# One tile in 64 of the last layer's pass fetched by SyncE, row by row, instead of gathered by GpSimd

**Profiler page.** How to read it: one execution, slowest core, us unless ns; L and a number is a source line. 1 busy time by engine, 2 the same in 40 slices (tenths; PEclk the granted TensorE clock), 3 DMA queues, 4 the chain that set the end, 5 groups by cost and what they waited for, 6 DMA issues and landing times. The chain is left out here.

```text
span 8489.4 us, 161448 instructions
## 1 busy us (share of the span) xinstructions
PE 5188.5 (61%) x38193; PEld 3764.9 (44%) x38194; DVE 4807.6 (57%) x21264; ACT 4209.0 (50%) x11642; POOL 4962.5 (58%) x5713
## 2 busy tenths in 40 slices
PE   4666666666654444444444448997566666666664
PEld 3565555555552222222222226885344444444443
DVE  5555555555545555555555558996555555555556
ACT  3555454455524343433343348994455555555554
POOL 5555555555535555555555547994555656666663
PEclk7888788888866666666666668998676677666666
DMA  4333333233334444444444446885222222222221
GB/s 115 92 87 87 86 87 86 79 87 87 87 84 130 128 128 128 128 127 126 127 130 128 129 125 212 268 268 210 59 62 61 63 61 63 63 63 63 63 63 42
DMA packets 672779, 908.53 MB, mean 107 GB/s; under 512 B 141174, under 2 KB 429928, under 8 KB 672441
## 3 DMA queue, kind: packets, MB, share of 16 engines
q1 hardware_dynamic: 502366, 605.50, 22.8%
q0 software_dynamic: 168944, 301.30, 14.6%
q10 hardware_dynamic: 1357, 0.47, 0.0%
HBM read 696.57 MB, written 210.28 MB: 107 GB/s over the span
## 5 line engine op out<-in xcount | busy, mean ns | idle before, releaser
L781 POOL DMA_INDIRECT rows<-src_rows,idx_slots x1563 | 1497.6, 958 | 1177.7 <-DVE pre L1489 622.8
L781 POOL DMA_INDIRECT rows<-rel_rows,idx_slots x1563 | 1491.4, 954 | 1027.6 <-issue 420.0
L781 POOL DMA_INDIRECT rows<-node_rows,idx_slots x1371 | 1310.5, 956 | 1012.5 <-issue 365.8
L1377 ACT ACTIVATE onehot<-ident,fresh_slots 128x128 f32<-128x128 f32 x3136 | 992.8, 387 | 883.9 <-remote 629.7
L1368 PE MATMUL bank<-onehot,ones 128*128 128x512 f32 x1568 | 1313.1, 934 | 4.2 <-ACT onehot L1377 4.2
L1465 PE MATMUL bank<-w_e,edge_in 128*128 128x256 f32 x784 | 424.3, 640 | 1394.7 <-DVE onehots L861 957.9
L1075 ACT ACTIVATE dst_pairs<-pre,minus_node 128x512 bf16<-128x512 int16 x816 | 577.9, 718 | 1143.7 <-remote 766.0
L1465 PEld LDWEIGHTS bank<-w_e,edge_in 128*128 128x128 f32 x784 | 187.5, 291 | 1859.2 <-issue 959.8
L1105 PE MATMUL bank<-by_chunk,dst_pairs 128*128 128x192 bf16 x6144 | 786.9, 274 | 248.0 <-issue 141.1
L1105 PE MATMUL bank<-wide_room,dst_pairs 128*128 128x192 bf16 x3264 | 486.6, 282 | 563.9 <-ACT dst_pairs L1079 484.8
L1177 DVE TENSOR_SCALAR dst_pairs<-pre,node_at 128x512 bf16<-128x512 int16 x1536 | 546.1, 356 | 460.7 <-remote 289.1
(11 more groups left out here) (306 smaller groups left out, 12121.3 us busy)
## 6 DMA issues: line engine op xcount, KB each, us to landing
edge_in<-dst_line SPq DMA_DIRECT2D x392, 256.0 KB
spill<-rows SPq DMA_DIRECT2D x392, 256.0 KB
rows<-spill SPq DMA_DIRECT2D x392, 256.0 KB, 3.1
hot_rows<-rows SPq DMA_DIRECT2D x98, 712.0 KB
onehots<-hot_rows SPq DMA_DIRECT2D x196, 356.0 KB, 3.5
onehots<-src_low SPq DMA_DIRECT2D x98, 512.0 KB
edge_in<-in_ea_l SPq DMA_DIRECT2D x98, 256.0 KB
edge_in<-in_eaT_l SPq DMA_DIRECT2D x392, 64.0 KB
```

Source lines behind the costliest of these rows:

```text
L781: pool.indirect_dma_start(out=to[:, b.slot(ROW_RING), g, :], out_offset=None, in_=table, in_offset=bass.IndirectOffsetOnAxis(ap=idx_slots[ ...
L1377: last = act.activation(diag[:, b.slot(2), g, :], ident[:, :], ACT.Copy, scale=fresh_slots[:, b.slot(2 * RING), g:g + 1])
```

**Starting point.**

| | us |
|---|---|
| time, median of 3 runs | 8537.42 (8528.54 to 8543.03) |
| the profiled execution's own time | 8491.17 |
| span of the profile | 8489.4 |
| GpSimd busy over the span | 4962.5 (58%) |
| VectorE busy | 4807.6 (57%) |
| TensorE busy (matmul) | 5188.5 (61%) |
| gathers of `rel_rows` on GpSimd, 1563 of 954 ns | 1491.4 |

**Task.**

```python
q = x[dst] @ Wq_w + Wq_bias
rel_emb = W_r.mean(axis=-1)[edge_type]
key_base = x_src @ Wk1 + rel_emb @ Wk2 + Wk_bias        # x_src = x[src]
score_base = jnp.einsum('eo,eo->e', q, key_base)
...
attn = jax.vmap(lambda s: _seg_softmax(s, dst, num_nodes), in_axes=1, out_axes=1)(scores)
mean_attn = attn.mean(axis=1)
for r in range(num_rel):
    msg = jnp.where((edge_type == r)[:, None], x_src @ W_r[r], msg)
out = jax.ops.segment_sum(msg * mean_attn[:, None], dst, num_segments=num_nodes)
```

**Modification.** Of each 64 tiles one (the last tile of batch 12 in every 16, from batch 28 on) is left out by GpSimd. For it SyncE loads a list of 128 row numbers into one partition of SBUF, reads nine of them at a time into registers, and starts one DMA of 512 bytes for each row, spread over the 15 other batches, into a spare place in SBUF (`staged`). When all have landed and the row slot is free, it copies the tile into the slot with one DMA. The waits for landed rows count accordingly. TensorE and VectorE run the pass in loop bodies of 16 batches in place of 8; ScalarE stays at 8. The table of row numbers in HBM gets 64 spare columns.

```diff
@@ -72,6 +72,10 @@
 LINE_GROUP = 2
 IDX_GROUP = 8
 GATHER_UNROLL = 2 * IDX_GROUP
+HAND_AT, HAND_TILE = GATHER_UNROLL - 4, TILES_PER_BATCH - 1
+HAND_STEPS = GATHER_UNROLL - 1
+HAND_PAD = GATHER_UNROLL * TILES_PER_BATCH
+HAND_ROWS = -(-P // HAND_STEPS)
 ONEHOT_RING = 8
 BANK = 512
 PARTS = 3
@@ -151,10 +155,29 @@
     return min(TILES_PER_BATCH, max(0, EDGE_TILES - b.off * TILES_PER_BATCH))
 
 
-def rows_landed(eng, sems, b):
+def handed(b):
+
+    return b.off % GATHER_UNROLL == HAND_AT and b.off < N_BATCHES and not (
+        b.i is None and b.off < GATHER_UNROLL)
+
+
+def rows_landed(eng, sems, b, s_hand=None):
 
     ring = len(sems)
-    eng.wait_ge(sems[b.slot(ring)], b.uses(ring) * 16 * TILES_PER_BATCH + 16 * tiles_gathered(b))
+    count = b.uses(ring) * 16 * TILES_PER_BATCH + 16 * tiles_gathered(b)
+    if s_hand is not None and b.slot(ring) == HAND_AT % ring:
+        before = b.off // GATHER_UNROLL - (0 if b.slot(GATHER_UNROLL) == HAND_AT else 1)
+        if b.i is None:
+            count -= 16 * max(0, before)
+        else:
+            per_turn = GATHER_UNROLL // ring * TILES_PER_BATCH
+            count = b.i * ((per_turn - 1) * 16) + 16 * (
+                (b.off // ring + 1) * TILES_PER_BATCH - before)
+        if handed(b):
+            eng.wait_ge(s_hand, (b.uses(GATHER_UNROLL) + 1) * 16)
+            if b.i is not None:
+                eng.nop(nofuse=True)
+    eng.wait_ge(sems[b.slot(ring)], count)
 
 
 def pipeline(eng, stages, unroll=UNROLL):
@@ -251,7 +274,7 @@
         look_line = nc.dram_tensor("look_line", (1, LOOK_TILES * P), I16).ap()
         hot_rows = nc.dram_tensor("hot_rows", (N_BATCHES // EDGE_GROUP, P, EDGE_GROUP * HOT), BF16).ap()
         batch_facts = nc.dram_tensor("batch_facts", (2, N_BATCHES), I32).ap()
-        rel_idx_rows = nc.dram_tensor("rel_idx_rows", (P, N_TILES), I32).ap()
+        rel_idx_rows = nc.dram_tensor("rel_idx_rows", (P, N_TILES + HAND_PAD), I32).ap()
 
 
         ident = sb("ident", [P, P])
@@ -307,6 +330,7 @@
 
 
         idx_slots = sb("idx_slots", [P, 2, IDX_GROUP * TILES_PER_BATCH], I32)
+        hand_idx = sb("hand_idx", [1, P], I32)
         rows = sb("rows", [P, ROW_RING, TILES_PER_BATCH, 3 * D])
         far_in = rows[:, :, :, :].rearrange("p s g f -> p (s g f)")[
             :, 0:ROW_RING * TILES_PER_BATCH * 2 * D].rearrange(
@@ -478,12 +502,13 @@
                 store_line(src_low, low_blocks, N_TILES)
                 store_line(look_line, look_out, LOOK_TILES)
                 sp.wait_ge(s_rel, 2)
-                sp.dma_start(rel_idx_rows, rel_idx).then_inc(s_out, 16)
+                sp.dma_start(rel_idx_rows[:, 0:N_TILES], rel_idx).then_inc(s_out, 16)
+                sp.dma_start(rel_idx_rows[:, N_TILES:], rel_idx[:, 0:HAND_PAD]).then_inc(s_out, 16)
                 sp.wait_ge(s_normed, 1)
                 sp.dma_start(node_rows.rearrange("(j p) d -> p j d", p=P), normed).then_inc(s_out, 16)
                 sp.wait_ge(s_copied, len(lines))
                 store_line(dst_line, dst_blocks, N_TILES)
-                sp.wait_ge(s_out, 16 * 8)
+                sp.wait_ge(s_out, 16 * 9)
 
             @block.scalar
             def _(act):
@@ -763,7 +788,8 @@
                    .then_inc(s_took, 1)
                 dve.tensor_copy(table_2_v[to, between, :], table_2_v[of, at, :]).then_inc(s_took, 1)
 
-        def gather_stage(pool, table, to, s_rows, s_idx, s_free, s_kept=None, some_looked_up=False):
+        def gather_stage(pool, table, to, s_rows, s_idx, s_free, s_kept=None, some_looked_up=False,
+                         some_handed=False):
             def gather(b):
                 if not tiles_gathered(b, some_looked_up):
                     return
@@ -776,6 +802,8 @@
                 if b.i is not None:
                     pool.nop(nofuse=True)
                 for g in range(tiles_gathered(b)):
+                    if some_handed and g == HAND_TILE and handed(b):
+                        continue
                     col = b.slot(IDX_GROUP) * TILES_PER_BATCH + g
                     half = b.slot(2 * IDX_GROUP) // IDX_GROUP
                     pool.indirect_dma_start(
@@ -785,7 +813,7 @@
                         .then_inc(s_rows[b.slot(ROW_RING)], 16)
             return gather
 
-        def index_stage(sp, indices, s_rows, s_idx, some_looked_up=False):
+        def index_stage(sp, indices, s_rows, s_idx, some_looked_up=False, s_hand=None):
 
             def load(first):
                 half = first.slot(2 * IDX_GROUP) // IDX_GROUP
@@ -803,15 +831,74 @@
                     for n in range(IDX_GROUP):
                         past = b.later(n - IDX_GROUP)
                         if not (some_looked_up and looked_up(past)):
-                            rows_landed(sp, s_rows, past)
+                            rows_landed(sp, s_rows, past, s_hand)
+                            if s_hand is not None and past.i is not None:
+                                sp.nop(nofuse=True)
                 load(nxt)
             load(Batch(None, 0, GATHER_UNROLL))
             return fetch
 
-        def end_gathers(pool, some_looked_up=False):
+        def hand_stage(sp, name, table, indices, to, staged, hand_idx, s_free, s_hand, s_row, s_list):
+
+
+            regs = [sp.alloc_register(f"{name}_row{n}") for n in range(HAND_ROWS)]
+            def nth(b):
+                return b.uses(GATHER_UNROLL)
+
+            def copy(b):
+                n = nth(b)
+                sp.wait_ge(s_row, n * P * 16)
+                if b.i is not None:
+                    sp.nop(nofuse=True)
+                free(sp, s_free, b, ROW_RING)
+                if b.i is not None:
+                    sp.nop(nofuse=True)
+                sp.dma_start(to[:, b.slot(ROW_RING), HAND_TILE, :], staged)\
+                  .then_inc(s_hand, 16)
+
+            def fetch(b, part):
+                first = part * HAND_ROWS
+                count = min(HAND_ROWS, P - first)
+                if part == 0:
+                    sp.wait_ge(s_list, nth(b) * 16)
+                    if b.i is not None:
+                        sp.nop(nofuse=True)
+                sp.reg_load(regs[0:count], hand_idx[0:1, first:first + count])
+                for n in range(count):
+                    at = sp.snap(regs[n], min_val=0, max_val=N_PAD * N_REL - 1)
+                    sp.dma_start(staged[first + n:first + n + 1, :], table[bass.ds(at, 1), :])\
+                      .then_inc(s_row, 16)
+
+            def hand(b):
+                at = b.off % GATHER_UNROLL
+                if at == HAND_AT:
+                    if handed(b):
+                        copy(b)
+                    nxt = b.later(GATHER_UNROLL)
+                    if b.i is not None or nxt.off < N_BATCHES:
+                        if handed(b):
+                            sp.wait_ge(s_hand, (nth(b) + 1) * 16)
+                            if b.i is not None:
+                                sp.nop(nofuse=True)
+                        sp.dma_start(hand_idx[:, :], indices[:, bass.ds(
+                            nxt.v * TILES_PER_BATCH + HAND_TILE, 1)].rearrange("p o -> o p"),
+                            allow_slow_non_contiguous=True)\
+                          .then_inc(s_list, 16)
+                elif at > HAND_AT:
+                    to_b = b.later(GATHER_UNROLL + HAND_AT - at)
+                    if b.i is not None or to_b.off < N_BATCHES:
+                        fetch(to_b, at - HAND_AT - 1)
+                else:
+                    to_b = b.later(HAND_AT - at)
+                    if handed(to_b):
+                        fetch(to_b, at + HAND_STEPS - HAND_AT)
+            return hand
+
+        def end_gathers(pool, some_looked_up=False, some_handed=False):
 
             for n, s in enumerate(gather_sems):
                 pool.wait_ge(s, 16 * sum(tiles_gathered(Batch(None, b), some_looked_up)
+                                         - (some_handed and handed(Batch(None, b)))
                                          for b in range(n, N_BATCHES, ROW_RING)))
             pool.dma_reset(range(gather_sems[0].num, gather_sems[-1].num + 1))
 
@@ -1583,6 +1670,7 @@
                     s_table, s_took, s_chain = (ph.sem(n) for n in ("table", "took", "chain"))
                     s_rows = ph.use(gather_sems)
                     s_ones = ph.sem("ones")
+                    s_hand, s_row, s_list = (ph.sem(n) for n in ("hand", "row", "list"))
                     block = ph.open()
 
                     def spread_bank(b):
@@ -1594,14 +1682,24 @@
                     @block.gpsimd
                     def _(pool):
                         pipeline(pool, [(0, gather_stage(pool, rel_rows, rows[:, :, :, 0:2 * D], s_rows, s_idx,
-                                                         [s_sum]))], unroll=GATHER_UNROLL)
-                        end_gathers(pool)
+                                                         [s_sum], some_handed=True))],
+                                 unroll=GATHER_UNROLL)
```

(21 more changed lines are left out.)

**Effect.** The kernel now needs 6.0% more time.

The changed kernel took 9027.58 us (median of 9 runs, 9007.31 to 9059.34) against 8527.28 us for the kernel before (10 runs): a ratio of 1.0595, with a 95% interval of 1.0575 to 1.0614. That is slower by 500 us, where 8512 us was forecast, and above the top of the range (8610).

The account below looks back on a forecast made before the run. The prediction took GpSimd's issue and the landing of its rows to pace the last layer's pass; 29 us for gathers and a shorter landing made 36 us in all, of which it counted on 25: 8512 us, range 8470 to 8610.

Parts of the forecast that it names:

- GpSimd's issue and the landing of its rows pace the pass: Last layer's pass: GpSimd's four gathers take 5.0 us of a 6.32 us batch; the rest it waits, mostly for landing rows.
- The forecast's 29 us for 23 gathers: Last layer's pass: leaving 23 tiles out of GpSimd's work saves 1.25 us each, 29 us.
- The wait that was read as typical after eight gathers: GpSimd, last layer's pass: some 2.6 us of waiting after eight gathers, so a pair of batches takes 12.40 us.
- nine rows at 0.33 us are 3.0 us of the 6.32 us of a batch: SyncE, last layer's pass: about nine added row issues per batch take 3.0 us of 6.32, so should stay off the path.
- the likeliest case: SyncE's added work taken as nine issues of 0.33 us a batch, 3.0 us; 8512 us predicted.
- the bad one: SyncE at 0.70 us an issue: nine rows 6.3 us, half a microsecond for reading registers, each such batch 0.5 us late.
- The 0.70 us of one index load: SyncE: one index load's issue time, used as the slow case, making nine rows 6.3 us.
- the loads of the target numbers stay off the path: SyncE, last layer's pass: these loads are asked for nearly three batches ahead, so the added row issues should not delay the pass.
- the longer loop bodies on TensorE and VectorE cost nothing: Last layer's pass: longer bodies halve the jumps of TensorE and VectorE; nothing was put on it.
- The rival, that SyncE becomes the limit: Last layer's pass: batches with row fetches late by 0.5 us, some 170 us in all, 8705 us; chance of slower 0.23.

**Why the prediction was wrong.**

The main cause: SyncE, which had spare time, was given more instructions than a turn of 16 batches has room for. Its turn takes 122 us (128 rows fetched one by one at 0.60 us, 15 reads of the list of row numbers into registers at 1.54 us, 22 us of the rest), while the pass before took 101 us a turn. All the loads of target numbers are issued by SyncE between the rows, so they came late, and VectorE waited 655 us in 2000 us for them where it had waited 2.3 us in 1700. A load itself was hardly slower, 3.01 us from its issue to its last packet and 2.76 us before. With 58 rows fetched in place of 128 the kernel took 8619.06 us beside 8628.39 for the kernel before (ratio 1.0007), and with all 128 transfers made from fixed rows, without registers, 8633.09 us (0.9998): the loss is the time of SyncE's instructions, and not the transfers.

Point by point:

- That GpSimd's issue and the landing of its rows pace the pass: this held. With one gather in four left out, and nothing put in its place, the kernel took 8154.62 us beside 8627.58, 1.21 us less for each gather. The forecast's 29 us for 23 gathers agrees with that number. (The wait that was read as typical after eight gathers came after four as often, 90 and 83 times in the 1700 us; the sum went by the mean and does not change.) Whether so few gathers really bring it stays open: the change with all of SyncE's part taken out took 8506.40 us beside 8522.24, a gain between 28 us and nothing, and in the kernels with 58 rows or with fixed rows no gain was to be seen. A gain of 28 us would be a ratio of 0.9968, outside both of their intervals (0.9987 to 1.0026 and 0.9980 to 1.0017).
- That nine rows at 0.33 us are 3.0 us of the 6.32 us of a batch, so that SyncE stays off the path: this is the step that failed. The 0.33 us was the length of one issue, read where SyncE had little to do. A row is three instructions, 0.43 us from start to start even when nothing disturbs them, as the changed kernel with GpSimd's gathers left out of this pass showed (8419.0 us, one run); the reads of the list, nine registers at a time, take 1.5 to 1.7 us on the mean, where the sum had none in the likeliest case and half a microsecond in the bad one, a size for these reads that no run shows (undisturbed, no read of nine took under 0.96 us); and the copy of the tile into its slot, the waits for it and for the next list, the jump and the loads that were there before make 16 to 22 us of a turn. Undisturbed that is 97 us of the 101, almost no room; the forecast had counted 48.
- What was not counted at all is that GpSimd's gathers hold SyncE up. Outside the runs of gathers a row took about 0.44 us, within them (each run taken a microsecond later) about 0.81 us, single instructions standing for 0.7 us. With the gathers left out not one of the 1843 rows had such an instruction. The 0.70 us of one index load, read ahead of the forecast as a bad case of an issue, was most likely such a hold-up: it began 1.3 us into a run of gathers, and of SyncE's instructions in the kernel before 105 of 750 within such runs took over 0.6 us, outside them 2 of 212. This would also explain why the turn settles at 122 us, though no run tests it: at the old pace GpSimd gathers for more of the time and a row costs more, 0.87 us without the waits in the kernel with 58 rows; as SyncE falls behind, GpSimd stands still for longer, and a row gets cheaper.
- That the loads of the target numbers stay off the path, as they are asked for nearly three batches ahead: this did not hold. A lead bridges a late moment. It does nothing against an engine that is short by 21 us in every turn.
- That the longer loop bodies on TensorE and VectorE cost nothing: this held. With them alone the kernel took 8632.55 us beside 8628.39 (ratio 1.0000).
- The rival, that SyncE becomes the limit and the time 8705 us: this was the mechanism, given too small a chance and too small a price: 1.3 us a batch over the pass before, not 0.5.

Two rows of the traces bear on the Trainium skill, page "Runtime: NRT & Kernel Launch", section "Instruction fetch mechanics". It puts a register load at about 200 ns for each register, which makes an estimate of 1.8 us for nine. In the trace of the kernel without gathers the reads of nine took 1.80 us on the mean, singly 0.96 to 2.19, and those of two 0.75, more than that rule gives. It also says that a jump out of the loaded instruction blocks stops the engine until they are fetched. SyncE's jump back, whose body grew by the rows, took 2.3 us in each turn, where it had taken 0.34 in the pass before. That agrees, but VectorE's jump shows no such stop: 0.23 us before and after, though its body grew from 276 to 550 instructions in the trace.

**What to carry to other kernels.**

An engine that looks idle has as much spare time as it waits in a round, and new work on it is to be counted in all its instructions: address registers, register reads, round trips of its own loads and the jump, not the length of one issue. Here, in each turn, 128 rows by hand took 77 us of SyncE, and their list reads 23 more, to save GpSimd 1.25 us. Before a queue that feeds the critical engine gets more work, put its whole round beside the round of the pass; if there is no clear margin, the lead of its loads will not help.

**What was not expected of the hardware.**

- GpSimd's indirect gathers slow SyncE's instruction stream, register instructions as well as DMA issues: 0.43 us a row with the gathers left out, 0.81 us (whole change) to 1.1 us (58 rows, waits left aside) within runs of gathers, with stops of some 0.7 us. In the same stretches no register instruction of the other four engines took over 0.15 us.
- The read of nine numbers from SBUF into registers costs SyncE more than four rows' fetches: 1.80 us on the mean against 0.43 us each, without any gathers beside it.
- What the gathers and SyncE share is not shown by these traces, and was not tried.
